# Rewriting the router of an attention and mixture-of-experts kernel: logits of rows not yet normed, group prefixes accumulated on TensorE, lists before gates

### Which function is being tuned?

```python
# x: (32, 32, 256); the drive of a Runge-Kutta integration with T = 32 steps, N = 256
h0 = rk4_scan(cond, cond, x, coupling, bias)             # (32, 32, 256): tokens 1024, width 256
h = rmsnorm(h0, ln_w)
q, k, v = h @ wq, h @ wk, h @ wv                         # 16 heads, 4 key/value heads, head size 128
o = causal_attention(rope(q), rope(k), v)                # over 32 positions
x1 = o @ wo + h0
ht = rmsnorm(x1, ff_ln_w).reshape(1024, 256)
logits = ht @ gate_w                                     # 8 experts
top_vals, top_idx = top_k(logits, 2)
gates = softmax(top_vals)
out = 0
for e in range(8):
    we = sum(gates * (top_idx == e), -1)
    out += we[:, None] * ((silu(ht @ w1[e]) * (ht @ w3[e])) @ w2[e])   # inner width 896
return x + out + x1
```

### What was edited?

The logits are made of rows not yet normed: the norm's weight goes into the gate matrix once (`gate_fw`), and the reciprocal norm multiplies the logits. Gating is split seven groups and one instead of six and two. Group prefixes come from accumulating products: each group's mask is added, by products with a matrix of ones, into the columns of all later groups, so PSUM holds prefix and total at once; the first seven groups are counted in the middle of the last output projection. Tile and place of a slot come from a shift and a mask of an integer. The token lists are made first, the gate lists after them; dummy products (`keep_busy`) stand before and after. Beside the router: the cosine product of head pair 8 moves ahead of `outputs_low`; the last transposition of probabilities changes place with four heads of an output projection; the gathered rows get two split buffers; and the experts' results are added into the output tensor itself, which has 128 more rows, cut off on the host, so the copy at the end is gone.

```diff
...
-GATED = ((0, GROUPS - 2), (GROUPS - 2, GROUPS))
+GATED = ((0, GROUPS - 1), (GROUPS - 1, GROUPS))
+X_PARTS = ((0, GROUPS - 2), (GROUPS - 2, GROUPS))
...
+BUSY = (5, 4)
...
-        rows_hl = Room(split_a).take(2, DC, P)
+        rows_hl = Room(split_a).take(2, 2 * DC, P).rearrange("p s (a c) n -> p s a c n", a=2)
...
-            sum_by_group = sum_dram[0:TOK, :].rearrange("(g p) n -> p g n", p=P)
-            for (lo, hi), to in zip(GATED, x_in):
+            sum_by_group = out[0:TOK, :].rearrange("(g p) n -> p g n", p=P)
+            for (lo, hi), to in zip(X_PARTS, x_in):
...
+            sp.wait_ge(sum_ready, 48)
             sp.wait_ge(y_out, 16 * SLOT_TILES)
-            sp.dma_start(out, sum_dram[0:TOK, :]).then_inc(out_done, 16)
-            sp.wait_ge(out_done, 16)
...
-                    out=sum_dram, out_offset=bass.IndirectOffsetOnAxis(ap=target_i[:, s:s + 1], axis=0),
+                    out=out, out_offset=bass.IndirectOffsetOnAxis(ap=target_i[:, s:s + 1], axis=0),
...
             outputs(u, 0)
             nc.scalar.preload_act_table(ACT.Sqrt)
-            norms(0)
             for m in range(2):
                 act.wait_ge(in_expert[m], 16)
             for q in range(UP_PIECES):
                 split_high(0, q, 0, 0)
             outputs(u, 1, LAST_MIX[1])
             sums(u, 0, LAST_OUT[0])
+            norms(0)
             copy_turned(0)
             sums(u, 1, LAST_OUT[1])
+            copy_turned(1)
             norms(1)
-            copy_turned(1)
             nc.scalar.preload_act_table(ACT.Exp)
             act.wait_ge(gexp_ok, 1)
             nc.scalar.activation(gtmp[:, 1, :], gtmp[:, 0, :], ACT.Exp).then_inc(gexp_ok, 1)
             nc.scalar.preload_act_table(ACT.Silu)
 
 
-            def copy_rows(s):
+            def copy_rows(s, par):
                 act.wait_ge(rt_mm, s + 1)
-                act.wait_ge(up_mm, s * 4 + 1)
-                nc.scalar.activation(rows_hl[:, 0].rearrange("p a b -> p (a b)"), bank[6][:, 0:D], ACT.Copy).then_inc(rt_ok, 1)
+                if not isinstance(s, int) or s > 1:
+                    act.wait_ge(up_mm, (s - 1) * 4 + 1)
+                nc.scalar.activation(rows_hl[:, par, 0].rearrange("p a b -> p (a b)"), bank[6][:, 0:D], ACT.Copy).then_inc(rt_ok, 1)
...
-            copy_rows(0)
+            copy_rows(0, 0)
             silu_half(0, 0)
+            copy_rows(1, 1)
             silu_half(0, 1)
-            copy_rows(1)
...
+                if hp == 7:
+                    cos_term(u, 8)
...
-                cos_term(u, lo)
-                cos_term(u, lo + 1)
+                if lo == 0:
+                    cos_term(u, 0)
+                    cos_term(u, 1)
                 for hp in range(lo, hi):
+                    if hp == 8:
+                        cos_term(u, 9)
                     sin_term(u, hp)
-                    if hp % 2 == 0 and hp + 2 < hi:
+                    if hp % 2 == 0 and hp + 2 < 8:
                         cos_term(u, hp + 2)
                         cos_term(u, hp + 3)
...
-            def second_norm(part):
+            def scales(part):
                 lo, hi = GATED[part]
-                if part == 0:
-                    outputs_low(u, 0)
                 dve.wait_ge(x2_ok, 1 + 2 * hi)
                 ts(rstd2[:, lo:hi], ssq2[:, lo:hi], 1.0 / D, NORM_EPS, ALU.mult, ALU.add).then_inc(var2_ok, 1)
                 dve.wait_ge(srt2_ok, part + 1)
                 nc.vector.reciprocal(rstd2[:, lo:hi], nrm2[:, lo:hi]).then_inc(var2_ok, 1)
                 dve.wait_ge(var2_ok, part * 2 + 2)
-                for g in range(lo, hi):
+
+            def second_norm(part):
+                for g in range(*GATED[part]):
                     stt(h2_all[:, g, :], x2[:, g, :], rstd2[:, g:g + 1], ffw_row[:, :], ALU.mult, ALU.mult).then_inc(h2_ok, 1)
 
             def choose(part):
 
                 lo, hi = GATED[part]
                 dve.wait_ge(lg_mm, hi)
-                nc.vector.tensor_copy(logits[:, lo:hi, :].rearrange("p g e -> p (g e)"),
-                                      bank[LOGIT_BANK[part]][:, lo * E:hi * E]).then_inc(lg_ok, 1)
+                tt(logits[:, lo:hi, :], bank[LOGIT_BANK[part]][:, lo * E:hi * E].rearrange("p (g e) -> p g e", e=E),
+                   rstd2[:, lo:hi].unsqueeze(2).to_broadcast([P, hi - lo, E]), ALU.mult).then_inc(lg_ok, 1)
                 dve.wait_ge(lg_ok, part + 1)
                 for g in range(lo, hi):
                     nc.vector.max(top_val[:, g, :], logits[:, g, :]).then_inc(top_ok, 1)
...
+            def one_hot(part):
+
+                lo, hi = GATED[part]
+                shape = [P, TOPK, hi - lo, E]
+                dve.wait_ge(top_ok, 2 * hi)
+                link(nc.vector.tensor_copy(idx_f[:, lo:hi, :], top_idx[:, lo:hi, 0:TOPK]))
+                iota_b = const[:, C_IOTA:C_IOTA + E].unsqueeze(1).unsqueeze(1).to_broadcast(shape)
+                link(tt(hot[:, :, lo:hi, :], iota_b,
+                        idx_f[:, lo:hi, :].rearrange("p g k -> p k g").unsqueeze(3).to_broadcast(shape), ALU.is_equal))
+                tt(mask[:, lo:hi, :], hot[:, 0, lo:hi, :], hot[:, 1, lo:hi, :], ALU.add).then_inc(mask_ok, 1)
+
+            def split_low(s, q, par, turn):
+                dve.wait_ge(up_high, s * UP_PIECES + q + 1)
+                tt(up_piece(par, q, 1), raw_piece(turn, q), as_f32(up_piece(par, q, 0)), ALU.subtract).then_inc(up_low, 1)
+
+            def add_x(part):
+                lo, hi = X_PARTS[part]
+                dve.wait_ge(h2_ok, hi)
+                dve.wait_ge(h2t_mm, hi)
+                tt(x2[:, lo:hi, :], x2[:, lo:hi, :], x_in[part], ALU.add).then_inc(x_added, 1)
+
+            dve.wait_ge(xcur_ok, PAIRS + 1)
+            outputs_low(u, 0)
+            tt(gate_fw[:, :, :], gate_sb[:, :, :], ffw_col[:, :].unsqueeze(2).to_broadcast([P, DC, E]), ALU.mult).then_inc(gate_ok, 1)
+            for q in range(UP_PIECES):
+                split_low(0, q, 0, 0)
+            outputs_low(u, 1, LAST_MIX[1])
+            scales(0)
+            second_norm(0)
+            choose(0)
+            one_hot(0)
+            dve.wait_ge(x_loaded, 32)
+            add_x(0)
+            scales(1)
+            choose(1)
+            dve.wait_ge(top_ok, 2 * GROUPS)
+            tt(gtmp[:, 0, :], top_val[:, :, 1], top_val[:, :, 0], ALU.subtract).then_inc(gexp_ok, 1)
+            one_hot(1)
+            second_norm(1)
+            add_x(1)
+
+            dve.wait_ge(cum_mm, 1)
+            total = bank[2][:, GROUPS * E:(GROUPS + 1) * E]
+            within = bank[2][:, 0:GROUPS * E].rearrange("p (g e) -> p g e", e=E)
+            low_b = const[:, C_LOW:C_LOW + E * E].rearrange("p (a b) -> p a b", a=E)
+
+            cube8 = logits[:, :, :]
+            link(tt(cube8, total.unsqueeze(2).to_broadcast([P, E, E]),
+                    const[:, C_START:C_START + E].unsqueeze(1).to_broadcast([P, E, E]), ALU.is_gt))
+            link(nc.vector.reduce_sum(cnt[:, 1, :], cube8, AX_X))
+            link(tt(cube8, cnt[:, 1, :].unsqueeze(1).to_broadcast([P, E, E]), low_b, ALU.mult))
+            link(nc.vector.reduce_sum(cnt[:, 2, :], cube8, AX_X))
+            link(ts(cnt[:, 0, :], cnt[:, 2, :], float(P), None, ALU.mult))
+            link(tt(offs[:, :, :], within, cnt[:, 0, :].unsqueeze(1).to_broadcast([P, GROUPS, E]), ALU.add))
+            link(tt(hot[:, :, :, :], hot[:, :, :, :], offs[:, :, :].unsqueeze(1).to_broadcast([P, TOPK, GROUPS, E]), ALU.mult))
+            link(nc.vector.reduce_sum(slot_sum[:, :, :], hot[:, :, :, :], AX_X))
+            link(nc.vector.tensor_copy(slot_u[:, :, :], slot_sum[:, :, :]))
+
+            n = TOPK * GROUPS
+            slots = slot_u[:, :, :].rearrange("p k g -> p (k g)")
+            tiles = [P, n, SLOT_TILES + 1]
+            link(ts(slot_tile[:, :], slots, 7, None, ALU.logical_shift_right))
+            link(ts(place[:, :], slots, P - 1, None, ALU.bitwise_and))
+            link(tt(tile_maps[:, 0], slot_tile[:, :].unsqueeze(2).to_broadcast(tiles),
+                    const[:, C_TILE:C_TILE + SLOT_TILES + 1].unsqueeze(1).to_broadcast(tiles), ALU.is_equal))
+            here = as_f32(tile_maps[:, 0])
             for k in range(TOPK):
-                link(tt(hot[:, k], iota_b, idx_f[:, :, k:k + 1].to_broadcast([P, GROUPS, E]), ALU.is_equal))
-            link(tt(mask[:, :, :], hot[:, 0], hot[:, 1], ALU.add))
-            assert n_rt[0] == N_MASK
+                some = slice(k * GROUPS, (k + 1) * GROUPS)
+                tt(tile_maps[:, 1, some], here[:, some],
+                   const[:, C_TOKEN:C_TOKEN + GROUPS].unsqueeze(2).to_broadcast([P, GROUPS, SLOT_TILES + 1]), ALU.mult).then_inc(placed, 1)
+            for i in range(0, n, PLACED_AT_ONCE):
+                some = slice(i, i + PLACED_AT_ONCE)
+                tt(at_place[:, some], place[:, some].unsqueeze(2).to_broadcast([P, PLACED_AT_ONCE, P]),
+                   const[:, C_PLACE:C_PLACE + P].unsqueeze(1).to_broadcast([P, PLACED_AT_ONCE, P]), ALU.is_equal).then_inc(placed, 1)
...
```

(161 more changed lines are left out.)

27 lines of the change are left out of this document (12 added, 15 removed).

### What does the profiler show before the change?

How to read it: one execution, slowest core, us unless ns; L and a number is a source line. 1 busy time by engine, 2 the same in 40 slices (tenths; PEclk the granted TensorE clock), 3 DMA queues, 4 the chain that set the end, 5 groups by cost and what they waited for, 6 DMA issues and landing times.

```text
span 606.0 us, 31755 instructions
## 1 busy us (share of the span) xinstructions
PE 526.2 (87%) x13027; PEld 481.8 (80%) x13028; DVE 404.9 (67%) x991; ACT 317.6 (52%) x838; POOL 100.8 (17%) x77
## 2 busy tenths in 40 slices
PE   4999999999697879988897782699999999999992
PEld 4888888888596868878786772589999999999981
DVE  3666666666478958839826729477777777787770
ACT  4555555555563734634643520366666666666650
POOL 0000000000022300300300000222333233233322
PEclk9999999999788989979978875599999999999997
DMA  5700000000500000000007135006655921122123
GB/s 160 317 0 0 0 0 0 0 0 0 183 0 3 2 1 3 1 2 1 1 0 253 47 109 174 27 13 213 184 163 146 349 40 19 33 35 30 22 27 87
DMA packets 21483, 40.06 MB, mean 66 GB/s; under 512 B 1984, under 2 KB 15680, under 8 KB 21184
## 3 DMA queue, kind: packets, MB, share of 16 engines
q1 hardware_dynamic: 16992, 33.53, 15.8%
q0 software_dynamic: 4464, 6.16, 6.0%
HBM read 34.44 MB, written 6.29 MB: 67 GB/s over the span
## 4 chain that ended last, share of the span: by engine, by line
PE 76%; DVE 12%; issue 6%; ACT 4%; POOLq 0%; DVEq 0%; POOL 0%; ACTq 0%
PE bank L1259 25%; PE bank L1171 14%; PE bank L1465 12%; PE bank L1193 7%; PE bank L1343 7%; PE bank L1454 3%; DVE split_inputs L945 2%; DVE work L894 2%; DVE work L899 2%; ACT work L588 2%; DVE work L904 1%; PE bank L1326 1%; PE bank L1379 1%; PE bank L1301 1%; PE bank L1426 1%
## 5 line engine op out<-in xcount | busy, mean ns | idle before, releaser
L1259 PE MATMUL bank<-split_weights,split_inputs 128*128 128x448 f32 (+1 forms) x600 | 143.5, 389 | 12.2 <-ACT work L641 10.1
L1259 PEld LDWEIGHTS bank<-split_weights,split_inputs 128*128 128x128 f32 x600 | 114.5, 195 | 24.5 <-ACT work L641 11.8
L995 DVE TENSOR_TENSOR split_weights<-work,split_weights 128x896 fp32r<-128x896 f32 x96 | 102.6, 1091 | 30.2 <-ACT split_weights L719 30.1
L1171 PE MATMUL bank<-work 128*32 128x64 f32 x5384 | 109.7, 224 | 8.3 <-ACT work L576 7.6
L719 ACT ACTIVATE split_weights<-work 128x896 fp32r (+1 forms) x96 | 87.8, 942 | 31.3 <-issue 30.1
L1171 PEld LDWEIGHTS bank<-work 128*32 128x32 f32 x5384 | 86.3, 110 | 12.9 <-issue 7.7
L1465 PE MATMUL bank<-work 128*128 x322 | 73.4, 379 | 0.5 <-ACT work L756 0.5
L514 POOL TENSOR_TENSOR work<-work 128x512 f32<-128x512 f32 x20 | 27.3, 1364 | 269.4 <-DVE work L899 269.4
L588 ACT ACTIVATE work<-bank 128x64 f32<-128x64 f32 x256 | 43.3, 221 | 51.5 <-PE bank L1171 51.5
L1259 PE MATMUL bank<-split_inputs,split_weights 128*128 128x256 f32 x480 | 64.4, 294 | 5.0 <-DVE split_inputs L888 1.8
L1259 PEld LDWEIGHTS bank<-split_inputs,split_weights 128*128 128x128 f32 x480 | 61.6, 201 | 6.7 <-issue 3.9
(11 more groups left out here) (144 smaller groups left out, 599.5 us busy)
## 6 DMA issues: line engine op xcount, KB each, us to landing
work<-w SPq DMA_DIRECT2D x24, 896.0 KB, 6.6
work<-wqkv SPq DMA_DIRECT2D x1, 2688.0 KB, 10.6
work<-wo SPq DMA_DIRECT2D x1, 1792.0 KB, 14.6
normed_rows<-trace SPq DMA_DIRECT2D x1, 1024.0 KB, 10.5
drive<-drive_in SPq DMA_DIRECT2D x1, 864.0 KB, 6.4
work<-x_tok SPq DMA_DIRECT2D x1, 768.0 KB, 4.7
sum<-drive SPq DMA_DIRECT2D x1, 768.0 KB, 3.8
work<-wqkv SPq DMA_DIRECT2D x1, 384.0 KB, 4.1
```

Source lines behind the costliest of these rows:

```text
L995: tt(up_piece(par, q, 1), raw_piece(turn, q), as_f32(up_piece(par, q, 0)), ALU.subtract).then_inc(up_low, 1)
L1171: last = mm(bank[to][own, 0:W], scale_of[scale][:, own], x, start=start, stop=stop, skip_group_check=True)
L1259: last = mm(out, stat_of(a), move_of(b), start=(at == 0), stop=(at == n - 1))
```

### How long did it take before?

| | before |
|---|---|
| time, median of 3 runs | 606.76 us (605.43 to 607.55) |
| the profiled execution: time, span | 607.82 us, 606.0 us |
| mean granted clock of TensorE | 0.933 of full |
| PE (TensorE) busy | 526.2 us, 87% |
| DVE (VectorE) busy | 404.9 us, 67% |
| ACT (ScalarE) busy | 317.6 us, 52% |
| POOL (GpSimd) busy | 100.8 us, 17% |
| chain that ended last | PE 76%, DVE 12%, issue 6%, ACT 4% |
| clock granted from 250 to 385 us, 385 to 400 us, 400 to 445 us | 0.81, 0.78, 1.00 |

### Faster or slower?

The kernel now needs 3.7% less time.

The changed kernel took 584.62 us (median of 4 runs, 582.41 to 585.35), the kernel before 607.15 us beside it. The ratio is 0.9627, with a 95% interval of 0.9589 to 0.9666: 22.5 us faster. The prediction said 588 us, 581 to 595.

What follows compares the result with a forecast made beforehand. The prediction took TensorE as the limit of the steady expert loop, unchanged there, and summed 606.8 - 9 (attention) - 2 (router) - 2 (first expert products) - 6 (tail copy) = 588 us, range 581 to 595.

Steps and rivals of the forecast that it cites:

- the mechanism: Attention pairs: projection products waited 10.1 us in all for ScalarE's swap of head pair 8, queued behind VectorE's four output subtractions.
- The term of 9 us: Attention pairs: with the cosine product of head pair 8 ahead of the output subtractions, about 9 us come off.
- The router's net of 2 us: Between last attention sum and first expert product: steps leave VectorE's chain, work is added ahead; net 2 us off.
- 3.5 us more ahead of the last sum: Ahead of the last sum: a seventh group and eight counting products enter TensorE's queue, about 3.5 us later.
- The start of the experts: First expert products: second row buffer and dummy products together take 2 us off.
- may raise the clock: First 24 expert products: dummy products may raise their clock, 7.62 us where twice the later 2.74 would be 5.5.
- The term of 6 us for the copy at the end: Tail: the copy of the sum into the output, 5.8 us with nothing beside it, goes; 6 us off.
- the prediction's 2 and 2: Router 2 us off net; second row buffer and dummy products at the first expert products together 2 us off.

### Why was the prediction right, and where its terms were off?

**The main cause is one instruction's place on VectorE.** The cosine product of head pair 8 stood behind the four output subtractions (2.47 us). ScalarE's swap of that head pair waited for it, and TensorE waited for the swap, 3.3 us in each of three attention pairs, since the second value product overwrites the bank. With that product ahead of the subtractions and nothing else changed, the kernel took 592.2 us against 606.9: 14.7 us, where the whole change gave 22.5. The prediction named the mechanism.

**The term of 9 us for it was too small.** It counted the waits (9.9 us) and not what the engine lost behind them. After each wait the six value products took 2.5 to 2.9 us instead of 1.55, and the 32 products behind those 1.9 to 2.1 us instead of 1.17; the granted clock of the attention stretch was 0.93 before and 0.98 after. The two rates lie close to a factor of two apart, as the levels 1.2 and 2.4 GHz do. With TensorE's waits filled with repeated products, and the swap as late as ever, the kernel took 600.2 us instead of 606.9, at a granted clock of 1.00 in that stretch: with the clock kept up, 6.7 us came off. That and the 9.9 us of waits make 16.6 us, more than the 14.7 us that the new order brought. Its clock was 0.97 in the stretch and not 1.00: 48 projection products of a later pair took 6.84 us, against 6.01 before, and 7.49 us in the changed kernel. The whole stretch fell by 14.3 us in the changed kernel, 9.7 us of it less idle time of TensorE and 4.6 us less busy time for the same products.

The Trainium skill, page "TensorE: Matmul & The Clock Gate", section "HAM oscillation — how this bites in real kernels", describes the same pattern for waits on transfers: a gap in each turn of a loop lets the clock fall, and the next burst starts slow. The traces agree for the most part, here with waits of 3.3 us for another engine: three kernels have three such waits each, and slow products follow eight of the nine; behind the ninth the six took 1.67 us and the 32 took 1.17 us.

**The router's net of 2 us came out near, but its price ahead of the last sum is not steady.** The prediction took 2 us off for the router: 3.5 us more ahead of the last sum, which leaves 5.5 us less behind it. The stretch from the last sum to the first expert product fell from 27.9 to 22.5 us; it measured 22.5 again in two other kernels with the new router, and 21.6 in the one without dummy products. Gone are the 1.8 us of group counting on VectorE, the copy of the counts, the edge comparison, and the norm ahead of the turning of the last rows. The price was paid ahead of the last sum: a seventh group to turn and multiply, 16 instructions of counting in the middle of an output projection, and ScalarE's copies behind the norm. Between the last two sums 20.1 us passed instead of 15.7, at nearly the same granted clock (0.66 and 0.67). Ahead of those, where the last probabilities are reordered, 1.2 us came back (15.3 us against 16.5 at 0.89 and 0.90; in two other kernels, both at the full clock, 13.9 against 15.0); no run has that reordering alone. Net +3.2 us, 3.5 predicted. But in three other kernels with the new router the stretch ahead of the last sum took 32.8 to 34.3 us, 0.5 to 2.1 us more than the 32.3 us of the kernel before, so the close fit of the 3.5 us is in part luck. The seventh group paid nothing: with the old split of six groups and two the changed kernel took 581.1 us, no slower than 584.6.

**The start of the experts gave 2.7 us, 2 predicted, but not for a steady reason.** The prediction had the turning of the second tile's rows leave a gap between the products, and dummy products that may raise the clock. The second buffer for the split rows does take that turning out of the gap, which shrank from 1.34 to 0.86 us. With slow first products (4.2 to 4.5 us for twelve) the stretch took 10.3 to 10.6 us, against 11.5 before, about 1.1 us. The rest, 1.5 us, came from the first twelve products running in 2.74 us in the profiled run of the changed kernel. In two other kernels with the same dummy products ahead they took 4.16 and 4.29 us, and 4.47 us without dummies. The kernel without dummies took 584.0 us against 584.6. So the prediction's "may raise the clock" was true of one execution, and no gain in time is shown. The Trainium skill, page "TensorE: Matmul & The Clock Gate", section "What's actually happening", says that activity is what releases the clock, and that the number of slow products at a kernel's start varies from run to run. The three times behind the same dummy products, 2.74, 4.16 and 4.29 us, vary too, in the middle of a kernel.

**The term of 6 us for the copy at the end was too large.** It measured 3.8 us with this part alone put into the kernel before (603.1 against 606.9), and the last stretch fell by as much in the changed kernel (208.3 to 204.6). The prediction took the copy's 5.8 us as all gone, because nothing ran beside it. But something else is waited for once the copy is gone: at the end SyncE waited 5.2 us for the copy and then 0.2 us for TensorE's queue, and without the copy it waited 1.9 us for that queue, 3.5 us less in all. The waits do not say what TensorE's queue still did then.

The two misses, 5 to 6 us too little and 2 us too much, partly cancel, so the sum of 588 lay 3.4 us above the measured time.

**What stays open.** The parts measured alone give 14.7 us (cosine order), 3.8 us (copy) and 7.8 us (all the rest: router, reordered probabilities, row buffers, dummy products), 26.3 in all, and together 22.5. Beside the other two parts the rest is thus worth 4.0 us, which is the prediction's 2 and 2; by itself it is worth twice that. In the kernel with the new router but the old cosine order and the old copy, the profile shows 6.1 us less from the last softmax division to the experts' steady loop, and 3.6 us less in the attention, where the instructions of TensorE are those of before: behind one of the three waits the clock did not fall. The stretch from the last softmax division to the last sum took 29.3 to 35.5 us at granted clocks of 0.88 to 0.75 among these kernels. The shortest, at the highest clock, was the kernel before with the cosine order alone; part of what that order wins there is lost again in the changed kernel. Why the clock falls behind one wait and not behind another of the same length was not settled. Nor was it settled whether the timed runs shared what the profiled ones show in the single stretches: all four runs of that kernel had a higher mean granted clock (0.946 to 0.949) than the kernel before beside it (0.933 to 0.936), but a mean over the kernel does not tell the stretch.

### What carries over to other kernels?

Before rewriting the stage that looks slow, list the waits of the bottleneck engine that repeat in the loop, and follow each back to the short instruction that stands behind long ones in another engine's queue; moving it added no instruction here and brought 14.7 us. Price such a wait at its length plus the slow products behind it, from rows at both rates. A transfer at the end of a kernel is not worth its whole length: look at what the end would wait for next.

### What did the runs show of the hardware that was not expected?

- Behind waits of the same 3.3 us, six value products took 1.67, 1.90, 1.98, 2.49, 2.86 and 2.93 us in different pairs and kernels, where 1.55 us is their time without a wait. The cost of a wait varies by over 1 us with nothing changed at it.
- Extra work on the bottleneck engine made the kernel faster: 36 products more, all in time that it would have waited, took off 6.7 us.
- SyncE waits at the end 1.9 us for TensorE's queue, though TensorE's last product ended at 576.0 us of 583.5.
- The same instructions do not always take the same time: the stretch ahead of the last sum took 35.46 us at a granted clock of 0.76 in the changed kernel and 34.11 us at 0.80 without the dummy products, which all stand behind it.
